# Another order of all four engines in the repeated step of a fused attention and gated-block kernel

## What was changed

It changes the order of the calls within `steady` on GpSimd, ScalarE, TensorE and VectorE, in this order in the diff. No instruction is added, taken away or given another size; the code ahead of the loop and after it stays. On TensorE the two `scores` calls become neighbours, as do `turn_gated(0)` and `turn_prob(0)`, `states(0, 1)` and `turn_x2(0)`, `turn_x2(1)` and `states(1, 0)`; `states(1, 1)` now stands alone. On ScalarE `soma_gelu(0)` stands ahead of `exps(0)`, and the cast of the next keys moves from the end of the step to its middle.

```diff
@@ -483,14 +483,14 @@
 
                 t.add(1)
                 t.add(2)
+                t.next_queries()
                 t.add(3)
                 t.add(4)
                 t.add(5)
                 t.add(6)
                 t.add(7)
-                t.next_queries()
+                t.root()
                 t.add(8)
-                t.root()
                 t.add(9)
                 t.add(10)
                 t.add(11)
@@ -498,9 +498,9 @@
                 t.add(13)
                 t.add(14)
                 t.add(15)
-                t.residual_beta()
                 t.leaving()
                 t.next_keys_low()
+                t.residual_beta()
 
             with pool.Fori(0, (PAIRS - 4) // 2) as i:
                 for u in range(2):
@@ -859,38 +859,38 @@
 
                 t.sum_high(0)
                 t.sum_high(1)
+                t.soma_gelu(0)
                 t.exps(0)
                 t.exps(1)
-                t.soma_gelu(0)
+                t.soma_gelu(1)
                 t.prob_high(0)
+                t.keep_gated(0)
                 t.prob_high(1)
-                t.soma_gelu(1)
                 t.temporal_tanh(0)
-                t.keep_gated(0)
                 t.temporal_tanh(1)
+                t.keep_gated(1)
                 t.gated_high(0)
                 t.gated_high(1)
-                t.keep_gated(1)
+                t.next_keys_high()
                 t.x2_high(0)
                 t.x2_whole(0)
-                t.squares(0)
                 t.x2_high(1)
                 t.x2_whole(1)
+                t.squares(0)
                 t.context_high(0)
+                t.context_high(1)
                 t.squares(1)
-                t.context_high(1)
+                t.hidden_shift()
                 t.variance()
-                t.hidden_shift()
                 t.hidden_gelu()
                 t.hidden_high()
                 t.context_put(0)
                 t.mods_tanh()
                 t.context_put(1)
+                t.gate_tanh(0)
                 t.keep_mods()
-                t.gate_tanh(0)
                 t.gate_tanh(1)
                 t.keep_turned_mods()
-                t.next_keys_high()
 
             with act.Fori(0, (PAIRS - 4) // 2) as i:
                 for u in range(2):
@@ -1311,57 +1311,57 @@
 
                 t.soma_sums(0)
                 t.near_unit(0)
+                t.near_unit(1)
                 t.scores(0)
-                t.near_unit(1)
                 t.scores(1)
                 t.near_unit(2)
                 t.near_unit(3)
                 t.soma_sums(1)
                 t.near_unit(4)
                 t.turn_gated(0)
-                t.near_unit(5)
                 t.turn_prob(0)
                 t.turn_prob(1)
+                t.near_unit(5)
                 t.near_unit(6)
                 t.temporal(0)
                 t.near_unit(7)
+                t.temporal(1)
                 t.near_unit(8)
-                t.temporal(1)
+                t.turn_gated(1)
                 t.near_unit(9)
+                t.attend(0)
                 t.near_unit(10)
-                t.attend(0)
                 t.near_unit(11)
-                t.turn_gated(1)
                 t.attend(1)
-                t.near_unit(12)
                 t.states(0, 0)
                 t.states(0, 1)
+                t.turn_x2(0)
+                t.near_unit(12)
+                t.turn_x2(1)
+                t.states(1, 0)
                 t.near_unit(13)
-                t.turn_x2(0)
+                t.states(1, 1)
                 t.near_unit(14)
+                t.near_unit(15)
                 t.output(0)
-                t.near_unit(15)
-                t.turn_x2(1)
+                t.output(1)
                 t.near_unit(16)
-                t.states(1, 0)
-                t.states(1, 1)
+                t.far(0)
                 t.near_unit(17)
-                t.output(1)
-                t.far(0)
                 t.hidden()
                 t.near_unit(18)
                 t.context_product(0)
+                t.near_unit(19)
                 t.context_product(1)
                 t.far(1)
-                t.near_unit(19)
+                t.near_unit(20)
                 t.mods()
-                t.near_unit(20)
+                t.near_unit(21)
                 t.gate_sums(0)
-                t.near_unit(21)
                 t.near_unit(22)
+                t.near_unit(23)
                 t.gate_sums(1)
                 t.turn_mods()
-                t.near_unit(23)
 
             with pe.Fori(0, (PAIRS - 4) // 2) as i:
                 for u in range(2):
@@ -1913,63 +1913,63 @@
             def steady(t):
 
                 t.sum_far(0)
+                t.near_unit(0)
                 t.sum_far(1)
-                t.near_unit(0)
                 t.sum_low(0)
                 t.least(0)
                 t.near_unit(1)
-                t.sum_low(1)
                 t.least(1)
                 t.near_unit(2)
+                t.sum_low(1)
                 t.near_unit(3)
                 t.near_unit(4)
+                t.row_inverse()
                 t.near_unit(5)
-                t.row_inverse()
                 t.near_unit(6)
                 t.prob_low(0)
                 t.prob_low(1)
                 t.near_unit(7)
+                t.temporal_gate(0)
                 t.near_unit(8)
-                t.temporal_gate(0)
+                t.temporal_gate(1)
                 t.near_unit(9)
-                t.temporal_gate(1)
                 t.gated_low(0)
                 t.near_unit(10)
+                t.near_unit(11)
+                t.residual(0)
+                t.residual(1)
                 t.gated_low(1)
-                t.residual(0)
-                t.near_unit(11)
-                t.residual(1)
+                t.weigh_states(0, 0)
+                t.weigh_states(0, 1)
                 t.near_unit(12)
-                t.weigh_states(0, 0)
+                t.x2_low(0)
                 t.near_unit(13)
-                t.near_unit(14)
-                t.weigh_states(0, 1)
-                t.x2_low(0)
-                t.near_unit(15)
                 t.context(0)
                 t.weigh_states(1, 0)
                 t.weigh_states(1, 1)
+                t.near_unit(14)
                 t.x2_low(1)
+                t.near_unit(15)
+                t.context(1)
                 t.context_low(0)
-                t.context(1)
                 t.near_unit(16)
                 t.context_low(1)
+                t.near_unit(17)
                 t.scale_output(0)
-                t.near_unit(17)
                 t.hidden_sum()
                 t.near_unit(18)
+                t.near_unit(19)
                 t.finish(0)
                 t.hidden_low()
                 t.scale_output(1)
                 t.finish(1)
-                t.near_unit(19)
                 t.near_unit(20)
                 t.near_unit(21)
+                t.near_unit(22)
+                t.near_unit(23)
+                t.gate(0)
                 t.mods_high()
-                t.near_unit(22)
-                t.gate(0)
                 t.mods_low()
-                t.near_unit(23)
                 t.gate(1)
 
             with dve.Fori(0, (PAIRS - 4) // 2) as i:
```

## The program it belongs to

```python
# x, f: (32, 256, 256); for each sequence b
q = x + embed[stage[b]][:, None]
x = x + softmax(q @ f.T) @ f
ctx = causal_ema(x, tau_ctx)
gated = x * sigmoid(concat([x, ctx]) @ Wg.T + bg)
h1 = gelu(x @ Wn1.T + bn1)
mod = 0.5 + sigmoid(h1 @ Wn2.T + bn2)                 # 32 of them
traces = [causal_ema(gated * mod[..., d], tau[d]) for d in range(32)]
temporal = sum(traces[d] * softmax(blend)[d])
gate = sigmoid(temporal @ Wtemp.T + btemp)
soma = gelu(x @ Wsoma.T + bsoma)
x = x + layernorm((soma * gate) @ Wout.T) * gamma + beta
```

## The kernel as it stood

| what | value |
|---|---|
| median of three runs | 619.65 us |
| profiled execution, its own time | 619.27 us |
| its span in the trace | 617.5 us |
| TensorE matmul busy (PE) | 598.2 us, 97% |
| VectorE busy (DVE) | 560.8 us, 91% |
| GpSimd busy (POOL) | 463.9 us, 75% |
| ScalarE busy (ACT) | 375.5 us, 61% |
| share of TensorE in the chain that ended last | 81% |
| mean granted TensorE clock | 0.996 |

### Profiler output for the unedited kernel

The page is one execution under the profiler, slowest core; times in us unless marked ns, Lnnn a source line. Parts: engine busy times, 40 slices in busy tenths (PEclk is TensorE's granted clock), DMA queues, the critical chain, the costliest instruction groups (busy, mean ns, idle before and its releaser), DMA issues.

```text
span 617.5 us, 12594 instructions
## 1 busy us (share of the span) xinstructions
PE 598.2 (97%) x3868; PEld 541.4 (88%) x3868; DVE 560.8 (91%) x1107; ACT 375.5 (61%) x831; POOL 463.9 (75%) x336
## 2 busy tenths in 40 slices
PE   8789999999999999999999999999999999999996
PEld 6677989898998989899898989989899998989795
DVE  5989899999999999899999999999999999999985
ACT  4684565847566584756658475666747566584523
POOL 2629986977878697786879778686977869695781
PEclk9989999999999999999999999999999999999999
DMA  6531040311304031140313104031310403100001
GB/s 235 175 119 35 2 153 37 116 39 48 140 34 151 36 117 36 42 145 34 133 53 107 46 34 153 34 124 56 100 59 34 153 34 120 53 17 2 35 1 69
DMA packets 14928, 48.02 MB, mean 78 GB/s; under 512 B 1938, under 2 KB 2104, under 8 KB 14904
## 3 DMA queue, kind: packets, MB, share of 16 engines
q1 hardware_dynamic: 14904, 47.73, 22.0%
HBM read 39.30 MB, written 8.42 MB: 77 GB/s over the span
## 4 chain that ended last, share of the span: by engine, by line
PE 81%; DVE 11%; issue 3%; ACT 3%; POOL 1%; DVEq 0%; POOLq 0%; ACTq 0%
PE nearP L997 12%; PE recP L1110 9%; PE tailP L1136 7%; PE attP L1022 6%; PE tailP L1212 5%; PE tailP L963 4%; PE attP L974 4%; PE tailP L964 4%; PE tailP L965 4%; PE recP L1171 4%; PE attP L963 3%; PE attP L964 3%; PE attP L965 3%; PE recP L1170 2%; PE recP L1174 2%
## 5 line engine op out<-in xcount | busy, mean ns | idle before, releaser
L395 POOL TENSOR_TENSOR acc<-acc,prod 128x960 f32<-128x960 f32 (+14 forms) x240 | 292.6, 1219 | 111.2 <-DVE prod L1584 98.9
L1584 DVE TENSOR_TENSOR prod<-nearP,gT 128x384 f32<-128x384 f32 (+10 forms) x351 | 175.8, 516 | 29.2 <-PE nearP L997 25.3
L997 PE MATMUL nearP<-ms,near 128*128 128x256 f32 (+4 forms) x512 | 153.2, 362 | 2.0 <-DVE prod L1584 0.9
L997 PEld LDWEIGHTS nearP<-ms,near 128*128 128x128 f32 x512 | 89.0, 189 | 15.2 <-issue 1.5
L1110 PE MATMUL recP<-gn,lv 128*128 128x256 f32 x256 | 61.0, 379 | 0.8 <-ACT gn L602 0.8
L1022 PE MATMUL attP<-kT,xT 128*128 128x256 f32 x240 | 59.2, 392 | 0.4 <-DVE xT L1458 0.4
L1022 PEld LDWEIGHTS attP<-kT,xT 128*128 128x128 f32 x240 | 47.2, 197 | 8.9 <-DVE xT L1458 1.3
L1110 PEld LDWEIGHTS recP<-gn,lv 128*128 128x128 f32 x256 | 47.0, 189 | 6.0 <-issue 1.0
L658 ACT CAST x2h<-attP 128x512 fp32r<-128x512 f32 x32 | 18.8, 588 | 50.5 <-PE attP L974 50.4
L674 ACT ACTIVATE prob<-tailP 128x256 f32<-128x256 f32 x60 | 22.4, 380 | 41.0 <-PE tailP L1136 41.0
L1717 DVE TENSOR_TENSOR Hw<-recP,wrep 128x512 f32<-128x512 f32 x64 | 43.6, 682 | 1.8 <-PE recP L1110 0.3
(11 more groups left out here) (203 smaller groups left out, 1786.1 us busy)
## 6 DMA issues: line engine op xcount, KB each, us to landing
xT<-in_x_chn SPq DMA_DIRECT2D x16, 512.0 KB, 4.2
kT<-in_f_chn SPq DMA_DIRECT2D x16, 512.0 KB, 6.1
kn<-in_f_pos SPq DMA_DIRECT2D x16, 512.0 KB, 3.4
xn<-in_x_pos SPq DMA_DIRECT2D x16, 512.0 KB, 3.4
out<-y SPq DMA_DIRECT2D x15, 512.0 KB, 2.7
bias<-bias_rows SPq DMA_DIRECT2D x15, 256.0 KB, 5.3
prod<-in_weights SPq DMA_DIRECT2D x1, 640.0 KB, 6.7
last_weights<-in_weights SPq DMA_DIRECT2D x1, 512.0 KB, 4.3
```

Source lines behind the costliest of these rows:

```text
L395: pool.tensor_tensor(d, d, src, ALU.add).then_inc(near_pool, 1)
L997: ins = pe.matmul(p[:, at:at + CHN * k], near[:, j, t * P:(t + 1) * P], ms[:, pr, :].rearrange("p (c k) -> p c k", k=CH)[:, :, 0:k], start ...
L1584: dve.tensor_tensor(dst, src, gv, ALU.mult).then_inc(near_dv, 1)
```

## On the chip

The edit saved 0.53% of the run time.

The changed kernel took 615.74 us (median of 4 runs, 615.49 to 616.37); the kernel before took 619.37 us in its 4 runs. The ratio is 0.9947, 95% interval 0.9935 to 0.9959: faster by 0.5%.

What follows compares the result with a forecast made beforehand. The prediction took TensorE to bound the repeated step. From 619.65 us it took off 4.9 us for the gelu's wait and added 1.4 us given back by the exponentials: 616.2 us, range 613.6 to 620.2.

Steps and rivals of the forecast that it cites:

- TensorE bounds the step: Repeated step: TensorE is busy 97% of the span, VectorE 91%; time moves only by TensorE's waits or its instructions' cost when reordered.
- Fewer groups of F32 instructions are worth nothing: TensorE's order: a group has no fixed cost, the 0.08 us is the last transpose shown late; three groups fewer count zero.
- The wait of 0.35 us in each of 14 steps: Ahead of the first temporal product: nearP product holds 0.66 us instead of 0.31, awaiting the first soma gelu; 4.9 us in all.
- Moving the first gelu removes the wait: ScalarE: moved ahead of exponentials and a table load, it ends about 5 us earlier, still two loads a step; wait goes.
- The exponentials give back 0.1 us a step: ScalarE: exponentials end about as late, while TensorE reaches prob's transposes some 0.6 us earlier; 1.4 us in all lost.
- The rest of the order looks free: Keys cast in an idle stretch of ScalarE, and transposes of x2 right behind the states, were claimed to cost nothing.
- The sum: Whole kernel: 619.65 - 4.9 + 1.4 = 616.2 us.
- The slower outcome: Exponentials or VectorE miss TensorE's earlier demand by 0.6 us a step, 8.4 us against 4.9 won: 623.2 us; slower, chance 0.14.

## Afterwards

### Why the prediction was right, and where its terms were off

The forecast was 616.2 us; 615.74 were measured.

**The main cause is ScalarE's order.** The first soma gelu (`soma_gelu(0)`) stood behind the exponentials and a table load and held up the first product of the temporal gate (`temporal(0)`) on TensorE, which overwrites the bank that the gelu reads: 0.35 to 0.42 us in a step. With this gelu alone put back behind the exponentials, the changed kernel took 618.84 us, 0.9992 of the kernel before (0.9983 to 1.0002). With only the two soma gelus moved on ScalarE and everything else as before, it took 613.92 us. So the places of the two gelus are enough for the whole gain, and without the first one's move the rest brings nothing that can be measured.

**TensorE bounds the step: right.** The three main step lengths differ by waits that TensorE's timeline shows: 36.19 us before; 35.80 with the two gelus moved alone, where the 0.39 us of the gelu's wait are gone; 35.90 after, with 0.09 us of a new wait.

**Fewer groups of F32 instructions are worth nothing: right.** The prediction took the 0.08 us that a product behind transposes holds longer for the last transpose, shown late. Merging TensorE's 12 groups to 9 in the old kernel gave 619.86 us (ratio 1.0008, 0.9999 to 1.0018). A filler product put between the two scores of the new one, one group more, gave 615.72 us with the same step of 35.90 us. The shortest step of all, 35.80 us, has 12 groups.

**The wait of 0.35 us in each of 14 steps: right in kind, too small.** The product ahead of the wait took 0.65 to 0.67 us in some steps and 0.58 to 0.60 in others, against 0.31 without a wait; one step of the longer kind was read. On the other side the first temporal product itself held 0.30 to 0.31 us after the wait, against 0.23 without one, and these 0.07 us were left out. The wait cost 36.19 - 35.80 = 0.39 us a step on average in 13 steps and 35.73 - 35.18 = 0.55 us in the first, 5.6 us in all, not 4.9.

**Moving the first gelu removes the wait: only half of the move.** The prediction spoke of the first gelu alone. That edit by itself, in the kernel before, did end the wait but made the kernel 1.3% slower, 627.65 us: the second table load then stood behind two casts that wait for TensorE, and the second temporal product waited 0.9 us for the second gelu. The change is safe because it also puts `soma_gelu(1)` ahead of `prob_high(0)`. The prediction counted the loads, two as before, and didn't ask where the second one lands.

**The exponentials give back 0.1 us a step: wrong.** The transposes of prob did come up sooner behind the exponentials, but not too soon. Before, the last exponential's read ended at 296.09 us, 0.73 us ahead of these transposes at 296.82, as ScalarE's timeline of the kernel before has it:

```profile
295.89 0.20 ACT L593 ACTIVATION_READ_ACCUMULATOR prob<-attP,negmax 128x1 f32 x1
```

After, 0.17 us were left (294.87 to 295.04). The transposes waited for the exponentials in the first step only, as TensorE's timeline of the changed kernel shows:

```profile
78.82 0.60 PE L974 MATMUL recP<-ident,gT 128*128 128x128 f32 x4
79.59 0.66 PE L974 MATMUL attP<-ident,prob 128*128 128x128 f32 x4 [0.16 <-ACT prob L593]
```

The four transposes ahead hold 0.77 us here and 0.44 in a later step: 0.33 us, once, where 1.4 us were forecast.

**The rest of the order looks free: this step failed.** It cost some 0.09 us in each of the later steps. Two filler products (`near_unit(10)` and `near_unit(11)`) now stand between the two attention products, and the second needs a bank that VectorE has not yet emptied: 0.44 us for the pair instead of 0.35. With the first gelu alone put back, the same pair took 0.35 us, since TensorE reached it later. So it isn't their standing side by side that costs, but TensorE's coming 0.1 us too early for VectorE, once the gelu's wait is gone. VectorE itself had waited 0.29 us for a cast of ScalarE, which now stands behind another copy. No run moved the pair or the cast alone, so which of the new places is to blame stays open; that the pair makes up the 0.10 us between the steps of 35.90 and 35.80 us rests on the traces.

**The sum** came out near because two errors cancel, which is luck. 5.6 us were won instead of 4.9; about 1.3 us were given back in the 13 later steps and 0.7 us in the first (35.87 against 35.18 us with the gelus moved alone), 2.0 us instead of 1.4. The difference is 3.6 us, as measured (619.37 to 615.74); 3.5 were forecast. Of the 0.7 us in the first step the trace shows 0.33 in the wait for the exponentials; the rest is not fully placed. The slower outcome, misses of 0.6 us a step, did not come.

### What to carry to other kernels

Where an engine that bounds the kernel waits a few tenths of a us in each step, look at the in-order list of the engine that releases it: here moving two calls there was worth more than a new order of all four (613.92 against 615.74 us). Follow a table load to the place where it lands, and don't put an instruction that needs it behind one that waits for another engine. When a wait goes, look at what the engine reaches next: two fillers in a row over two banks are free only as long as the engine that reads the banks is ahead, and the same pair took 0.35 us with the old wait ahead of it and 0.44 without.

### What the runs showed of the hardware

A change between F32 and F32R matmuls costs nothing that a step of 36 us shows: 0.00 us for one group more, although the product behind a group of 256-column F32 matmuls appears some 0.18 us longer in the trace (0.42 us against 0.23). The F32 records that precede it show that much less: eight of them hold 1.54 us ahead of an F32R product, sixteen in a row 3.26 us, which is 1.72 us for eight more.

A product that had to wait also held TensorE longer itself: the first temporal product 0.31 us against 0.23, the second one 0.34 against 0.23 where only the first gelu was moved, the second filler of the pair 0.27 against 0.18. This is part of what such a wait costs, beside the idle time.

A change of ScalarE's function table took 1.32 us from the end of the last exponential's read to the gelu in the changed kernel (294.87 to 296.19 us, the load itself 1.28). The loads stand directly ahead of the first instruction that needs the other table, in the order of the list: with only the first gelu moved the second load ran at 301.69 us, behind the two casts and right ahead of the second gelu at 302.99, though the exponentials were long done. The Trainium skill, "ScalarE: Activation LUTs", section "What ACT_TABLE_LOAD costs", gives 1283 ns for the load, with which this trace agrees, and some 1380 ns of draining besides for each change of set; no such time lies between load and gelu or ahead of the load here, where 1.32 us is the whole change.
